# Issuing a tower kernel's scratch stores from ScalarE instead of SyncE

## The chip, the cores and the metric

The kernel runs on one core of one Trainium2 chip. The metric is the device time of one execution in microseconds (us); lower is better. Three executions of the kernel before took 903.04, 903.68 and 906.33 us, median 903.68.

## The reference

A batch of 2048 samples looks up 39 fields in 39 tables (32 numbers a row), giving `x` of 2048 x 39 x 32. Two layers combine fields pairwise for each of the 32 dimensions, the second with half of the first's outputs, and the result is summed over the dimensions. A three-layer tower with a few dense inputs ends in one number per sample. All of it is float32.

```
e = stack([tbl_f[ids[:, f]] for f in range(39)], axis=1)          # 2048 x 39 x 32
conv1 = einsum('bid,bjd,ijk->bkd', e, e, W1)                      # 128 outputs
hidden1, final1 = conv1[:, :64], conv1[:, 64:]
conv2 = einsum('bid,bjd,ijk->bkd', e, hidden1, W2)                # 128 outputs
z = sum(concatenate([final1, conv2], axis=1), axis=2)
h = relu(concatenate([z, dense_ctx], axis=1) @ W_top1 + b_top1)
y = relu(h @ W_top2 + b_top2) @ W_top3
```

## The kernel before, in words

The batch is cut into 16 tiles of 128 samples (`TILES`), each tile into 4 quarters (`QUARTERS`); the text numbers the quarters n = 4t + q from 0 to 63. Each engine has its own program, written out by hand, and meets the others at semaphores alone. An engine waits in its program's order: whatever stands behind a wait waits as well, and that holds for the DMAs that it issues.

**GpSimd** (line 260) gathers a tile's rows with 39 indirect DMAs, one for each field, into one of two buffers `x_rows`. It starts on tile t when tile t-2 has been turned and stored. The first 20 fields are part 0, the other 19 part 1 (`PARTS`), each with its own semaphore.

**SyncE** (line 206) does three things in one order. `store_x` (L216) writes a gathered part into a scratch tensor `x_fields` in HBM, field-major, with four DMAs, one for each quarter. `wrap_x` (L220) copies the first 20 fields behind the last, so that shifted windows of 39 fields can be read without a break. `load_arrays` (L233) loads for one quarter four arrays of 117 rows, each out of three shifted windows, with 12 DMAs; there are three sets of arrays, so loads of quarter n wait until the products of quarter n-3 have been summed. Ahead of the loads of quarter q = 2 SyncE waits for part 0 of the next tile and stores it; ahead of those of q = 3 it makes the copy and waits for part 1 of the next tile and stores it (`STORE_AT`).

**ScalarE** (line 347) copies three of a quarter's arrays into PSUM as factors (`hold`, an ACTIVATE at L349 into `held_ps`), squares one (`square`, L373), spreads the turned rows on a block diagonal (`spread_x`), and takes results out of PSUM: `take_gram` (two steps a quarter, four copies each), `take_z`, `take_top1`, `take_top2`, `take_y`. The order is written out per quarter in the loop at line 451; ScalarE holds factors one to two quarters ahead. It issues two small DMAs, the dense inputs (L352) and the result (L438), once for each pair of tiles.

**VectorE** (line 273) turns the gathered rows of a tile (`turn_x`, L281), makes the seven products of a quarter (`multiply`, L307, and L298 for the second product; there is one L298 for each quarter, so its n-th start tells where the kernel is) and turns the sums (`turn_hidden`, L315).

**TensorE** (line 501) sums the seven products of a quarter (L518), makes the two gram steps of the quarter before after the fourth and the seventh product (L536), the z step of the tile before in q = 1 (L546, L551), and after an odd tile, so in even tiles, the tower's steps in q = 2 and q = 3 (L565 to L584). A gram step writes both banks of `aux_ps`, and the next one has to wait until ScalarE has copied the last: this couples TensorE to the order of ScalarE's program closely.

## Time and profile before

| | |
|---|---|
| median of three executions | 903.68 us |
| the profiled execution's own time | 906.93 us |
| its span, first to last instruction | 904.8 us |
| mean granted TensorE clock | 0.962 |
| TensorE busy | 750.9 us (83%) |
| ScalarE busy | 615.5 us (68%) |
| VectorE busy | 609.6 us (67%) |
| GpSimd busy | 589.8 us (65%) |
| DMA | 153.89 MB, mean 170 GB/s |

The profile is of one execution of its own, with 2.1 us outside its span. Busy time leaves out waits, register work and the issue of DMAs, so SyncE has none at all, and a DMA issued by ScalarE doesn't count as busy either. A time in a timeline is measured from the first instruction. The name of a queue (SPq, ACTq) marks instructions of a sequencer, as the issue of a DMA. A share is over all stages; what decides at each stage is the wait that ends last there.

### The profile page before, as it was taken

The page shows a single profiled execution, that of the slowest core. Times are in us where ns is not written, and L with a number is a line of the kernel's source. Part 1 is how long each engine was busy: PE and PEld are TensorE (multiplying, and loading weights), DVE is VectorE, ACT ScalarE, POOL GpSimd, SP SyncE. Part 2 cuts the span into 40 slices and gives each one's busy share as a digit, 9 for nine tenths or more (in the row PEclk, how much of TensorE's full clock was granted, in tenths as well). Part 3 has the DMA queues.
Part 4 walks back from the last instruction along what each step waited for, and adds up shares of the span by engine and source line. Part 5 has one row for each costly group of instructions (what it writes and reads, how often), then busy time and mean ns, then how long its engine had stood idle before and what let it go on. Part 6 is the DMA issues. An engine that isn't in the chain of part 4 may idle for free.

```text
span 904.8 us, 25667 instructions
## 1 busy us (share of the span) xinstructions
PE 750.9 (83%) x10784; PEld 512.6 (57%) x10784; DVE 609.6 (67%) x550; ACT 615.5 (68%) x1002; POOL 589.8 (65%) x628
## 2 busy tenths in 40 slices
PE   0005298796999899999998999989989999889977
PEld 0002156464675667676665767566757666656756
DVE  2016397685679587887687777966887778776720
ACT  0003386784789678888878777867877787867851
POOL 6777777777777777777777777777777777400000
PEclk9999689898999999999999999999999999989988
DMA  5257686887788778888888888877887788865500
GB/s 160 43 98 157 149 210 159 210 181 181 166 197 217 177 176 189 201 204 196 193 191 209 198 186 194 200 183 178 189 222 177 195 192 195 189 178 135 123 1 1
DMA packets 146790, 153.89 MB, mean 170 GB/s; under 512 B 105138, under 2 KB 116004, under 8 KB 146292
## 3 DMA queue, kind: packets, MB, share of 16 engines
q1 hardware_dynamic: 126436, 141.86, 62.9%
q0 software_dynamic: 19968, 10.26, 9.2%
q8 instruction: 85, 1.39, 0.7%
q14 instruction: 29, 0.24, 0.1%
q10 hardware_dynamic: 272, 0.14, 0.1%
HBM read 141.94 MB, written 15.47 MB: 174 GB/s over the span
## 4 chain that ended last, share of the span: by engine, by line
POOL 65%; issue 21%; PE 10%; DMA 1%; ACT 1%; SPq 1%; POOLq 0%; ACTq 0%
POOL x_rows L267 65%; PE hidden_ps L518 4%; PE aux_ps L536 2%; PE aux_ps L551 1%; PE aux_ps L576 1%; PE aux_ps L546 1%; SPq L216 1%; DMA array<-x_fields 1%; DMA x_rows<-in_tbl,ids_sb 0%; PE aux_ps L565 0%; ACT gram_x L349 0%; PE aux_ps L566 0%; ACT gram_h L349 0%; DMA ids_sb<-in_ids 0%; PE aux_ps L584 0%
## 5 line engine op out<-in xcount | busy, mean ns | idle before, releaser
L267 POOL DMA_INDIRECT x_rows<-in_tbl,ids_sb x624 | 589.6, 945 | 192.5 <-issue 189.9
L307 DVE TENSOR_TENSOR array<-held_ps,array 117x1024 f32<-117x1024 f32 x256 | 302.0, 1214 | 50.6 <-ACT held_ps L349 44.7
L349 ACT ACTIVATE held_ps<-array 117x1024 f32<-117x1024 f32 x192 | 196.2, 1022 | 157.7 <-DMA array<-x_fields 149.3
L518 PE MATMUL hidden_ps<-pairs,w_pair 117*32 117x256 f32 (+1 forms) x3072 | 206.3, 399 | 72.3 <-DVE pairs L307 67.2
L518 PE MATMUL hidden_ps<-array,w_pair 117*32 117x256 f32 x4096 | 248.8, 383 | 1.0 <-issue 1.0
L307 DVE TENSOR_TENSOR pairs<-held_ps,array 117x1024 f32<-117x1024 f32 x128 | 154.5, 1207 | 125.4 <-DMA array<-x_fields 85.2
L536 PE MATMUL aux_ps<-x_diag,hx 64*128 64x80 f32 x2048 | 149.9, 288 | 65.9 <-ACT gram_x L349 42.4
L536 PEld LDWEIGHTS aux_ps<-x_diag,hx 64*128 64x128 f32 x2048 | 130.2, 195 | 120.6 <-ACT gram_x L349 56.0
L518 PEld LDWEIGHTS hidden_ps<-array,w_pair 117*32 117x32 f32 x4096 | 126.0, 110 | 87.4 <-issue 6.6
L518 PEld LDWEIGHTS hidden_ps<-pairs,w_pair 117*32 117x32 f32 (+1 forms) x3072 | 96.3, 114 | 139.6 <-issue 83.5
L349 ACT ACTIVATE gram_h<-aux_ps 64x320 f32<-64x320 f32 x256 | 110.2, 430 | 38.7 <-PE aux_ps L536 31.7
L349 ACT ACTIVATE gram_x<-aux_ps 64x320 f32<-64x320 f32 x256 | 111.0, 433 | 3.0
L349 ACT ACTIVATE x_diag<-hx 32x640 f32<-32x640 f32 x128 | 102.0, 797 | 2.3
L298 DVE TENSOR_TENSOR pairs<-held_ps,array 39x1024 f32<-39x1024 f32 x64 | 77.8, 1216 | 31.8 <-DMA array<-x_fields 29.6
L551 PE MATMUL aux_ps<-gram_h,w_second 128*128 128x128 f32 x640 | 76.0, 278 | 0.0
L551 PEld LDWEIGHTS aux_ps<-gram_h,w_second 128*128 128x128 f32 x640 | 73.0, 192 | 2.9 <-issue 2.9
L373 ACT ACTIVATE pairs<-array 39x1024 f32<-39x1024 f32 x64 | 67.1, 1048 | 0.8
L281 DVE STREAM_TRANSPOSE hx<-x_rows 128x1248 f32<-128x1248 f32 x16 | 37.8, 2364 | 38.6 <-DMA x_rows<-in_tbl,ids_sb 38.6
L315 DVE STREAM_TRANSPOSE hx<-hidden_ps 128x512 f32<-128x512 f32 x64 | 45.2, 706 | 8.9 <-PE hidden_ps L518 8.9
L546 PE MATMUL aux_ps<-gram_x,w_final 128*64 128x128 f32 x640 | 40.6, 284 | 4.7 <-ACT gram_x L349 4.0
L546 PEld LDWEIGHTS aux_ps<-gram_x,w_final 128*64 128x64 f32 x640 | 37.0, 142 | 11.6 <-ACT gram_x L349 10.5
L418 ACT ACTIVATE top<-aux_ps,bias 128x256 f32<-128x256 f32 x48 | 20.1, 472 | 23.7 <-PE aux_ps L576 12.4
(23 smaller groups left out, 158.7 us busy)
## 6 DMA issues: line engine op xcount, KB each, us to landing
array<-x_fields SPq DMA_DIRECT2D x768, 156.0 KB
x_rows<-in_tbl,ids_sb POOLq DMA_INDIRECT x624
x_fields<-x_rows SPq DMA_DIRECT2D x64, 80.0 KB
x_fields<-x_fields SPq DMA_DIRECT2D x16, 320.0 KB
x_fields<-x_rows SPq DMA_DIRECT2D x64, 76.0 KB
w_second<-in_w_pairs SPq DMA_DIRECT2D x1, 1280.0 KB
w_final<-in_w_final SPq DMA_DIRECT2D x1, 640.0 KB
wt<-in_w_top SPq DMA_DIRECT2D x1, 512.0 KB
```

The source lines that it names most:

```text
L267: pool.indirect_dma_start(out=x_rows[p][:, f * DIM:(f + 1) * DIM], out_offset=None, in_=tables[f], in_offset=bass.IndirectOffsetOnAxis(ap= ...
L281: nc.vector.transpose(hx[p][:, :, HID:HID + FIELDS].rearrange("p (q l) f -> p f l q", q=QUARTERS), x_rows[p][:].rearrange("p (f l q) -> p ...
L298: nc.vector.tensor_tensor(bufs[into][0:FIELDS, :], factor[0:FIELDS, :], bufs[1][SHIFTED:SHIFTED + FIELDS, :], ALU.mult).then_inc(products, 1)
L307: nc.vector.tensor_tensor(bufs[into][0:rows, :], factor[0:rows, :], bufs[sbuf_m][0:rows, :], ALU.mult).then_inc(products, 1)
L315: nc.vector.transpose(out, hidden_ps[n % 2][:].rearrange("p (h l d) -> p h l d", h=KHALVES, d=DIM))\
L349: return nc.scalar.activation(out, in_, ACT.Copy)
L373: nc.scalar.activation(bufs[PRODUCTS[REST][2]][SHIFTED:SHIFTED + FIELDS, :], bufs[0][0:FIELDS, :], ACT.Square).then_inc(squared, 1)
L418: last = nc.scalar.activation(out[:, m, :], bank[:, k * WIDE:(k + 1) * WIDE], ACT.Relu, bias=bias[:, m:m + 1])
L518: last = nc.tensor.matmul(hidden_ps[n % 2][KTILE * g:KTILE * (g + 1), h * half:(h + 1) * half], w_pair[0:rows, c, h * KTILE:(h + 1) * KTIL ...
L536: last = nc.tensor.matmul(aux_ps[r][:, k * GCOLS:(k + 1) * GCOLS], hx[t % 2][rows, block, :], x_diag[rows, block, :, :, :].rearrange("p g ...
L546: last = nc.tensor.matmul(bank[HID * half:HID * (half + 1), 0:TILE], w_final[:, f, :], gram_x[:, f, :], start=f < 2, stop=f >= HALF_F - 2)
L551: last = nc.tensor.matmul(bank[:, 0:TILE], w_second[:, f, :], gram_h[:, f, :], start=f == 0, stop=f == HALF_F - 1)
```

## The change

The stores of gathered rows and the copy in the scratch are issued by ScalarE; SyncE keeps the loads of ids, constants and arrays. For tiles 1 to 4 (`GATHER_BOUND = 4`, tested as t < 4 with t the tile before) `store_x(t+1, 0)` stands at the end of ScalarE's q = 1, and the copy and `store_x(t+1, 1)` stand in q = 2, behind both gram steps and the spread and ahead of the holds of the next tile. For later tiles `store_x(t+1, 0)` stands at the end of q = 0 and the copy and `store_x(t+1, 1)` at the end of q = 1. The stores of part 1 have a semaphore for each quarter, and each quarter's loads wait for theirs alone. For tiles 1 to 4 VectorE turns the sums of quarter n-2 ahead of the tile's `turn_x`. The ids of all tiles come with two DMAs at the start. One start-up copy of ScalarE (L442) stands behind tile 0's stores.

```diff
-STORE_AT = (2, 3)
+GATHER_BOUND = 4
...
-        ids_sb = [sb(f"ids_sb{p}", [TILE, FIELDS], I32) for p in range(2)]
+        ids_sb = sb("ids_sb", [TILE, TILES * FIELDS], I32)
...
+        stored = [sem(f"x_twice_stored{p}") for p in range(2)]
+        stored_once = [[sem(f"x_once_stored{p}_{q}") for q in range(QUARTERS)] for p in range(2)]
...
             def load_arrays(t, q):
                 n = t * QUARTERS + q
+                sp.wait_ge(stored_once[t % 2][q], 16 * (t // 2 + 1))
                 if q == 0:
-                    sp.wait_ge(stored[t % 2][1], STORED * (t // 2 + 1))
                     sp.wait_ge(wrapped[t % 2], 16 * (t // 2 + 1))
...
-            store_x(0, 0)
-            wrap_x(0)
-            store_x(0, 1)
-            load_ids(2)
             for t in range(TILES):
                 for q in range(QUARTERS):
-                    if q == STORE_AT[0] and t + 1 < TILES:
-                        store_x(t + 1, 0)
-                    if q == STORE_AT[1] and t + 1 < TILES:
-                        wrap_x(t + 1)
-                        store_x(t + 1, 1)
-                        if t + 3 < TILES:
-                            load_ids(t + 3)
                     load_arrays(t, q)
...
+                gather_bound = q == 0 and 0 < t <= GATHER_BOUND
+                if gather_bound:
+                    turn_hidden(turned)
                 if q == 0:
                     turn_x(t)
...
-                    if c == HIDDEN_TURN_AT[q] and turned >= 0:
+                    if c == HIDDEN_TURN_AT[q] and turned >= 0 and not gather_bound:
                         turn_hidden(turned)
...
+            def store_x(t, k):
+                f, fields = PARTS[k]
+                act.wait_ge(gathered[t % 2][k], 16 * fields * (t // 2 + 1))
+                for q in range(QUARTERS):
+                    rows = x_rows[t % 2][q::QUARTERS, f * DIM:(f + fields) * DIM].rearrange("b (f d) -> b f d", d=DIM)
+                    to = x_fields[t][f:f + fields, q * QCOLS:(q + 1) * QCOLS].rearrange("f (b d) -> b f d", d=DIM)
+                    act.dma_start(to, rows).then_inc(stored_once[t % 2][q] if k else stored[t % 2], 16)
+
+            def wrap_x(t):
+                act.wait_ge(stored[t % 2], STORED * (t // 2 + 1))
+                act.dma_start(x_fields[t][FIELDS:XROWS, :].rearrange("f (q c) -> (f q) c", q=QUARTERS),
...
             load_ctx(0)
+            store_x(0, 0)
+            wrap_x(0)
+            store_x(0, 1)
             act.wait_ge(cleared, 1)
...
+                elif q == 2 and t < GATHER_BOUND:
+                    hold(ahead, 2)
+                    spread_x(t, 1, (0, 1))
+                    if t and t % PAIR == 0:
+                        take_top1(t - 1)
+                    take_gram(n - 1, 0)
+                    take_gram(n - 1, 1)
+                    spread_x(t, 1, (2, 3))
+                    wrap_x(t + 1)
+                    store_x(t + 1, 1)
+                    hold(ahead + 1, 0)
+                    square(ahead + 1)
+                    hold(ahead + 1, 1)
...
+                if t + 1 < TILES:
+                    if q == (1 if t < GATHER_BOUND else 0):
+                        store_x(t + 1, 0)
+                    if q == 1 and t >= GATHER_BOUND:
+                        wrap_x(t + 1)
+                        store_x(t + 1, 1)
```

## Rows read from the trace of the kernel before

**Rows 1.** The page's groups of instructions: GpSimd's gathers, busy and idle.
```profile
L267 POOL DMA_INDIRECT x_rows<-in_tbl,ids_sb x624 | 589.6, 945 | 192.5 <-issue 189.9
```

**Rows 2.** Chain that ended last, 781 to 803 us: start, length in us, what.
```profile
781.59 4.44 DMA x_rows<-in_tbl,ids_sb
...
786.05 0.60 SPq L216
...
789.03 3.03 SPq L216
...
792.10 1.26 SPq L233
...
793.82 5.16 DMA array<-x_fields
...
799.00 1.03 ACT held_ps L349
```

**Rows 3.** Waits of SyncE's queue, whole span: us in total, times, longest.
```profile
SPq L216 <- DMA x_rows<-in_tbl,ids_sb: 127.2, 17, 22.2
```

**Rows 4.** Timeline of SyncE, tiles 0 and 1: start, length, instruction, count.
```profile
53.38 2.65 SPq L216 DMA_DIRECT2D x_fields<-x_rows  x4
...
57.99 1.98 SPq L233 DMA_DIRECT2D array<-x_fields  x5
...
82.49 2.66 SPq L216 DMA_DIRECT2D x_fields<-x_rows  x4
85.19 6.01 SPq L233 DMA_DIRECT2D array<-x_fields  x12
91.24 0.54 SPq L220 DMA_DIRECT2D x_fields<-x_fields  x1
102.01 2.65 SPq L216 DMA_DIRECT2D x_fields<-x_rows  x4
```

**Rows 5.** Timeline of VectorE: second product of quarters 0, 4, 16 and 60.
```profile
68.69 1.22 DVE L298 TENSOR_TENSOR pairs<-held_ps,array 39x1024 f32<-39x1024 f32 x1 [1.64 <-DMA array<-x_fields]
...
127.04 1.22 DVE L298 TENSOR_TENSOR pairs<-held_ps,array 39x1024 f32<-39x1024 f32 x1
...
280.26 1.22 DVE L298 TENSOR_TENSOR pairs<-held_ps,array 39x1024 f32<-39x1024 f32 x1
...
815.48 1.22 DVE L298 TENSOR_TENSOR pairs<-held_ps,array 39x1024 f32<-39x1024 f32 x1
```

**Rows 6.** Timeline of ScalarE: z of tile 12; quarters 2 of tiles 13 and 14.
```profile
749.98 0.28 ACT L349 ACTIVATE z<-aux_ps 128x128 f32<-128x128 f32 x1 [3.09 <-PE aux_ps L551]
...
806.65 1.01 ACT L349 ACTIVATE held_ps<-array 117x1024 f32<-117x1024 f32 x1
...
813.17 1.03 ACT L349 ACTIVATE held_ps<-array 117x1024 f32<-117x1024 f32 x1
```

**Rows 7.** Timeline of TensorE: gram steps late for ScalarE's copy, idle before.
```profile
764.80 1.12 PE L536 MATMUL aux_ps<-x_diag,hx 64*128 64x80 f32 x16 [1.65 <-ACT gram_x L349]
...
802.94 2.00 PE L536 MATMUL aux_ps<-x_diag,hx 64*128 64x80 f32 x16 [2.97 <-ACT gram_x L349]
```

**Rows 8.** Busy times in windows: us, PE, PEld, DVE, ACT, POOL, clock, DMA share, GB/s.
```profile
324.00:375.00 51.00, 50.86 (x753) 34.49 (x755) 37.76 (x35) 40.02 (x66) 38.49 (x42) 1.00 0.80 185
762.00:811.00 49.00, 42.10 (x595) 28.68 (x587) 38.00 (x35) 36.35 (x59) 15.65 (x17) 0.93 0.78 198
811.00:860.00 49.00, 48.86 (x715) 33.08 (x713) 35.33 (x33) 38.19 (x65) 0.00 (x0) 1.00 0.49 120
```

**Rows 9.** All 128 stores on SyncE's queue: duration in ns, least/median/most.
```profile
L216 SPq DMA_DIRECT2D x_fields<-x_rows x128: 587/642/4977, 29.6 to 789.0; - x128
```

**Rows 10.** Timeline of SyncE around the stores of tile 15's part 0.
```profile
742.53 25.60 SPq L233 DMA_DIRECT2D array<-x_fields  x36
768.18 10.86 SPq L216 DMA_DIRECT2D x_fields<-x_rows  x4
779.08 6.20 SPq L233 DMA_DIRECT2D array<-x_fields  x12
```

**Rows 11.** Timeline of ScalarE's small DMA beside its copies, quarter 2 of tile 12.
```profile
711.65 0.47 ACT L418 ACTIVATE top<-aux_ps,bias 128x256 f32<-128x256 f32 x1 [0.52 <-PE aux_ps L566]
711.66 0.32 ACTq L352 DMA_DIRECT2D z_ctx<-in_dense_t  x1
712.02 0.47 ACT L418 ACTIVATE top<-aux_ps,bias 128x256 f32<-128x256 f32 x1
```

More of the change, by code:

```diff
@@ L173, in dlrm_tower @@
         consts = sem("consts_loaded")
-        ids_loaded = [sem(f"ids_loaded{p}") for p in range(2)]
+        ids_loaded = [sem("first_ids_loaded"), sem("other_ids_loaded")]
         gathered = [[sem(f"gathered{p}_part{k}") for k in range(len(PARTS))] for p in range(2)]
-        stored = [[sem(f"x_stored{p}_part{k}") for k in range(len(PARTS))] for p in range(2)]
+        stored = [sem(f"x_twice_stored{p}") for p in range(2)]
+        stored_once = [[sem(f"x_once_stored{p}_{q}") for q in range(QUARTERS)] for p in range(2)]
         wrapped = [sem(f"x_wrapped{p}") for p in range(2)]
@@ L235, in load_arrays @@
                           .then_inc(loaded[n % SETS][m], 16)
-            for t in range(2):
-                load_ids(t)
+            for part, cols in enumerate((slice(0, FIELDS), slice(FIELDS, TILES * FIELDS))):
+                sp.dma_start(ids_sb[:, cols], ids[:, cols]).then_inc(ids_loaded[part], 16)
             for dst, src in CONSTS:
                 sp.dma_start(dst, src).then_inc(consts, 16)
-            store_x(0, 0)
-            wrap_x(0)
-            store_x(0, 1)
-            load_ids(2)
             for t in range(TILES):
                 for q in range(QUARTERS):
-                    if q == STORE_AT[0] and t + 1 < TILES:
-                        store_x(t + 1, 0)
-                    if q == STORE_AT[1] and t + 1 < TILES:
-                        wrap_x(t + 1)
-                        store_x(t + 1, 1)
-                        if t + 3 < TILES:
-                            load_ids(t + 3)
                     load_arrays(t, q)
@@ L262, in _ @@
                     pool.wait_ge(x_turned, t - 1)
-                    for k in range(len(PARTS)):
-                        pool.wait_ge(stored[p][k], STORED * (t // 2))
-                pool.wait_ge(ids_loaded[p], 16 * (t // 2 + 1))
+                    pool.wait_ge(stored[p], STORED * (t // 2))
+                    for q in range(QUARTERS):
+                        pool.wait_ge(stored_once[p][q], 16 * (t // 2))
+                pool.wait_ge(ids_loaded[int(t > 0)], 16)
                 for f in range(FIELDS):
@@ L471, in _ @@
                     take_gram(n - 1, 1)
+                elif q == 2 and t < GATHER_BOUND:
[11 more added lines that the diff above has]
+                    hold(ahead + 1, 1)
+                elif q == 3 and t < GATHER_BOUND:
+                    if t and t % PAIR == 0:
+                        take_top2(t - 1)
+                        take_y(t - 1)
+                    take_gram(n - 1, 0)
+                    take_gram(n - 1, 1)
+                    hold(ahead, 2)
+                    hold(ahead + 1, 0)
+                    square(ahead + 1)
+                    hold(ahead + 1, 1)
                 elif q == 2:
@@ L647, in lay_out @@
         .reshape(TILES, QUARTERS, GRAM_STEPS, SIDES, GBLOCKS, SGROUPS, FIELDS)
-        .transpose(0, 3, 5, 2, 4, 1, 6).reshape(BATCH, FIELDS),
+        .transpose(3, 5, 2, 4, 1, 0, 6).reshape(TILE, TILES * FIELDS),
         "w1_pairs": pairs,
```

19 lines of the change are left out of this document (4 added, 15 removed).

## The prediction

> **What bounds the kernel now.** I read the chain of work that ended last first. Up to 781.6 us it is GpSimd alone: 624 gathers, 945 ns each and 0.3 us between them, 1.249 us a gather, 48.7 us a tile, with no wait for another engine [rows 1]. The change takes nothing off a gather, so the last one lands at 786.0 us in either kernel [rows 2]. What can move is how soon the kernel can end after that. Of the span of 904.8 us, 118.8 lie behind 786.0.
>
> The same chain shows what follows there: four stores by SyncE, 786.05 to 792.06, then an array load whose data land at 799.0, where ScalarE has stood waiting for them [rows 2]. That load is not of tile 15, which was just stored, but of quarter 59, tile 14's last: SyncE had it behind its wait for the gather. The waits of SyncE's queue show 127.2 us in 17 such waits [rows 3]. In tile 1 it is plain: the loads of quarter 2 go out at 85.19, behind the stores at 82.49, and those of quarter 3 after 102.01, though tile 0's data had been in the scratch since 58 us, when the first loads began [rows 4]. So the kernel is locked to the gathers with a lag: the second product of tile 15 starts at 815.48 [rows 5], 29.4 us after the last gather has landed, and 89.3 us before the end.
>
> The windows show what is idle beside it. In an odd tile TensorE is full (50.86 of 51 us), in an even one it has 6.9 us idle of 49 [rows 8]; each odd window also holds the tower's last steps. Of those 6.9 us, 2.97 are a gram step late for a copy of ScalarE, which was itself waiting for the array load at 799.0 [rows 2, 7]. VectorE's 38 us a tile don't bind.
>
> **Part one: the wait leaves SyncE.** Loads of q = 2 and q = 3 go out when their set is free. *At tile 1:* quarter 2's loads go out right behind quarter 1's, and quarter 3's wait for quarter 0's sums and no longer for a gather. The first loads of tile 1 then set the pace: part 1 has landed at 102.0, the four stores take 2.65, the first of them lands some 2.0 us after its issue (in tile 0 the last was issued by 56.0 and the loads began at 57.99), so the first loads go out at about 104.6 [rows 4]. From the first load to the tile's second product it took 10.7 us in tile 0 (57.99 to 68.69); I take 9 to 11, so 114 to 116 instead of 127.04 [rows 4, 5]: 11 to 13 us gained at tile 1. *At tile 15*, if nothing but the gather binds: landing 786.0; stores on ScalarE 2.65 (788.7); then ScalarE's own order from the hold of quarter 59 to the first hold of tile 15 takes 6.5 us (806.65 to 813.17), and the second product comes 2.3 us later, at 797.5 [rows 5, 6]. By the loads: first store landed 788.6, three loads 1.1, landing 5.2 as at 793.82, so 794.9 for the first array and no later than the other way [rows 2]. That is the floor: 815.5 - 797.5 = 18.0 us less.
>
> **Part two: ScalarE takes nine issues a tile.** Eight stores at a median of 642 ns and a copy at 0.54 make 5.7 us a tile [rows 4, 9]. They aren't busy time, but everything behind them in ScalarE's program waits: holds, and copies of gram steps for which TensorE waits. ScalarE is busy 36 to 40 us of 49 to 51 [rows 8], so 5.7 fit, and what counts is the place. (a) Part 0, end of q = 0, 2.6 us: next comes the z step, for which ScalarE waits 3.09 us anyway [rows 6]. Free. (b) The copy and part 1, end of q = 1, 3.2 us: behind it stand a hold, a spread, a hold, a square and then the copy of a gram step, and there TensorE is late already without them, by 1.65 us in tile 13 [rows 7]. In an odd tile I charge all of it, less 0.9 us, since an issue runs while copies that stand ahead of it are under way (a DMA that stands behind two copies was issued at 711.66, as the first of them began) [rows 11]: 2.3 us. In an even tile the tower's step of TensorE covers most; 1.0 us, an estimate between 0 and 3.2. Together +3.3 a pair of tiles. Bounds: from below 0, if issues hide under running copies throughout; nothing excludes a small gain, but I see no row for one. From above, the four stores that took 10.86 us on SyncE, behind a burst of array loads [rows 10]: 8.2 us over the 2.65, in each of two places a tile. ScalarE's issue falls beside such a burst as well, since loads of quarter n+3 and the end of ScalarE's quarter n both follow TensorE's quarter n. I take the values of an empty queue because ScalarE's ring holds no array loads, and keep the other end for the range.
>
> The Trainium skill, "Perfetto Trace Analysis", section "DMA Instruction — HWDGE (DVE, Sync)", has the descriptor generator as one block, locked by the sequencer that uses it. By that rule a store of ScalarE could stand behind each of SyncE's issues in a burst; the trace of before has no large DMA on ScalarE's queue beside one, and cannot show it.
>
> **Part three: the first tiles.** For tiles 1 to 4 the wait for the gather stands in ScalarE's q = 2, ahead of the holds of the next tile but with q = 2's grams done, and the turning of sums stands ahead of `turn_x`: TensorE can finish the old tile meanwhile, apart from q = 3's grams, which stand behind the holds. ScalarE's path around a tile there is 38 busy, 5.7 of issues and 5 or so of waits for TensorE, close to 49: the lag gained at tile 1 stays, and I lose nothing and add nothing: 12 us ahead at tile 4, where the second product was at 280.26 [rows 5].
>
> **Small parts.** The wait for one quarter's store instead of four saves up to 2.0 us once, at tile 0, and later tiles don't inherit it, as the gather binds. One load of ids before the first gather is as large as before; the second, 300 KB, is needed 49 us later. The start-up copy behind tile 0's stores takes 0.9 us at 56, before arrays land. Reuse of `x_rows`: the second product comes behind the tile's turning, 29.4 us after the last gather has landed, while the gathers that overwrite the buffer start only when the next tile's have been issued, some 44 us after that landing (48.7 less the 4.4 that it took to land); if this cover of some 15 us went, GpSimd would wait and each further us would cost one. All of these: 0.
>
> **The sum.** A pair of tiles took (815.48 - 280.26) / 5.5 = 97.3 us [rows 5]. Less the 3.0 that the late load cost TensorE, plus 3.3 for ScalarE's issues: 97.6, practically the gathers' own 97.4. So the 12 us of tile 4 shrink by 5.5 x 0.3 = 1.6, to 10.4, and some part of the remaining 7.6 down to the floor of 18.0 may come. I take 11.5. Against the profiled execution: 906.9 - 11.5 = 895.4. That one stands 3.3 us over the median of three; from 903.7 it is 892.2. I say 892. This case's own range is 885 (the floor) to 899.
>
> **Rivals.** *Slower: ScalarE becomes the bound.* Place: the stores at the end of q = 1, then of q = 0. Price: if four stores take 5 to 8 us instead of 2.6, q = 1 costs 2.4 to 5.4 more in every tile, 4.8 to 10.8 a pair, or 26 to 59 us over 5.5 pairs, against 12 gained. It decides from 2.2 us over a pair: from there the gain is gone. A middle case, 6 a pair, gives 903.7 + 33 - 11.5 = 925; nearer the point where it decides, 912. For it: the row of 10.86 us, and that TensorE is already late for ScalarE [rows 7, 10]. Against it: in tile 0 and for most parts 1 the same stores took 2.65 [rows 4], and a ring of its own. *The gain is used up.* Pairs of 99 to 99.5 instead of 97.6 cost 8 to 10 us: 900 to 902. The same rows, half the size. *The wait only changes hands.* ScalarE stops for the gather where SyncE did, with its grams behind it, and the lag stays near 29 us: 903. Against it: for tiles 5 on ScalarE comes to its wait at about the time when the part has landed, and what stands behind it is nearer to the new tile's products. *Only bandwidth counts.* The Trainium skill, "DMA: Bandwidth & Descriptors", section "Issuing engines are not separate DMA queues", says that issuing from several engines saves only the sequencer's time. Landing times in my sum are the old ones, so this leaves it; the 127 us of waits in the queue's order are what I count on [rows 3].
>
> **How the numbers follow.** Gain near the sum or better: 0.57. Used up or the wait changed hands: 0.20, of which a third falls over the line of 0.5% (4.5 us, about what a measurement of this kernel can tell from no change). Slower: 0.23, some of it within 0.5%. So faster 0.63, same 0.17, slower 0.20. Range 884 to 912: the floor less 2 us, the rivals up to where ScalarE's extra is 3.7 a pair (903.7 - 12 + 20).
>
> **What would show it.** Right: GpSimd without waits up to 782; array loads of quarter 2 right behind quarter 1's and of quarter 3 well before 102 us; second products of tile 1 near 115 and of tile 15 near 804; SyncE's waits all for TensorE or stores; ScalarE's stores at 0.6 to 0.7 us each; pairs of 97 to 98 us. Wrong: stores of several us on ScalarE's queue, TensorE idle for `gram_x` in every quarter behind them, pairs over 99.5, the chain through ScalarE's queue instead of GpSimd.

## The result, and the profile after

The kernel after takes 985.94 us, median of three (985.65 to 988.64), against 903.68: a ratio of 1.0914, 95% interval 1.0886 to 1.0943. The forecast was 892.0 in a range of 884 to 912; it missed in sign, and by 74 us beyond its range. The profiled execution has a span of 984.0 us against 904.8, and a mean granted TensorE clock of 0.922 against 0.962. Some executions of one and the same kernel take up to 3.4% longer than its others at a lower granted clock, so ratios below are of the faster executions alone, medians are of all of them, and what is read from a trace belongs to its one execution, whose time the table gives.

The first lines of the page, and its group for the gathers:

```profile
span 984.0 us, 25713 instructions
...
PE 777.7 (79%) x10784; PEld 525.2 (53%) x10784; DVE 612.3 (62%) x550; ACT 616.4 (63%) x1002; POOL 589.5 (60%) x628
...
L242 POOL DMA_INDIRECT x_rows<-in_tbl,ids_sb x624 | 589.3, 944 | 244.0 <-issue 185.3
```

ScalarE, VectorE and GpSimd did the same work in the same time as before. TensorE's same 10784 matmuls took 27 us more, as more of them ran at half clock. GpSimd's gathers cost what they did [rows 1], but the engine now stood idle for 244.0 us ahead of them instead of 192.5: it waits for buffers that VectorE hasn't turned (40.9 us) and that haven't been stored, and the last gather was issued at 832.7 instead of 781.6. So the bound of before is no bound any more.

The second product of quarters 4, 16 and 60, on VectorE's timeline (to be held against [rows 5], which have 127.04, 280.26 and 815.48):

```profile
121.36 1.22 DVE L273 TENSOR_TENSOR pairs<-held_ps,array 39x1024 f32<-39x1024 f32 x1 [1.28 <-DMA array<-x_fields]
...
313.99 1.22 DVE L273 TENSOR_TENSOR pairs<-held_ps,array 39x1024 f32<-39x1024 f32 x1 [1.11 <-DMA array<-x_fields]
...
896.12 1.22 DVE L273 TENSOR_TENSOR pairs<-held_ps,array 39x1024 f32<-39x1024 f32 x1 [0.97 <-DMA array<-x_fields]
```

Three readings split the loss. At tile 1 the kernel is 5.7 us ahead. At tile 4 it is 33.7 us behind. From tile 4 to tile 15 it takes 582.1 us instead of 535.2, that is 105.8 us a pair of tiles instead of 97.3, and loses another 46.9. The tail is 1.4 us shorter. Together: 33.7 + 46.9 - 1.4 = 79.2, the difference of the two spans.

**What a boundary between early tiles looks like now.** ScalarE's timeline, start of tile 3 (start, length, instruction; in brackets the wait ahead of it):

```profile
233.41 0.55 ACTq L342 DMA_DIRECT2D x_fields<-x_fields  x1
234.00 0.66 ACTq L338 DMA_DIRECT2D x_fields<-x_rows  x1
...
242.60 1.03 ACT L327 ACTIVATE held_ps<-array 117x1024 f32<-117x1024 f32 x1 [6.32 <-DMA array<-x_fields]
```

and TensorE's in the same place:

```profile
249.47 1.01 PE L608 MATMUL aux_ps<-top,wt 128*1 128x256 f32 x2 [9.92 <-ACT top L410]
```

The last gather of tile 3 had been issued at 196.8 us; the store stands in ScalarE's program behind both gram steps of q = 2, so it went out at 234. Then come a store, a load, the first hold, and TensorE, which waits for what ScalarE does behind those holds, stands for 9.9 us. Tile 1's boundary is the same: the part landed at 102, its first store was issued at 107.33, and TensorE then stood for 10.49 us.

**What a later pair looks like.** Windows of tiles 9 and 10, from the second product of tile 9 to that of tile 11, before and then after (columns: window, length, then busy time and instructions of PE, PEld, DVE, ACT and POOL, granted clock, DMA share, GB/s):

```profile
521.50:618.30 96.80, 92.11 (x1324) 62.69 (x1324) 75.25 (x69) 75.58 (x123) 73.02 (x79) 0.96 0.84 194
577.00:681.00 104.00, 94.76 (x1344) 63.96 (x1344) 75.54 (x68) 76.62 (x125) 73.03 (x78) 0.95 0.74 181
```

TensorE has 9.2 us idle here instead of 4.7, and is busy 2.7 us longer. The chain that ended last can be followed from 327 us on; seven of the boundaries of tiles 5 to 15 have a stretch like this, one of them with the copy in the place of the store (start, length, what):

```profile
616.99 0.12 ACTq L342
...
617.15 3.28 DMA x_fields<-x_rows
620.45 0.30 SPq L218
...
621.22 4.80 DMA array<-x_fields
626.05 1.03 ACT held_ps L327
...
629.99 2.00 PE aux_ps L560 x16
632.00 5.48 PE hidden_ps L542 x64
```

ScalarE issues the copy and the store, the store takes 3.28 us to land, SyncE has stood waiting for it, its load takes 4.80 us, ScalarE has stood waiting for that, and TensorE for ScalarE: 9 us from the store to a hold. This hold is the new tile's first, and behind it in ScalarE's q = 2 stands the copy of a gram step, without which TensorE, still in the old tile, stands idle for 6.10 us until 629.99. The waits, whole span (total, times, longest):

```profile
ACT held_ps L327 <- DMA array<-x_fields: 85.5, 35, 7.2
PE aux_ps L560 <- ACT gram_x L327: 76.0, 16, 10.5
ACT held_ps L327 <- issue: 47.9, 16, 5.6
POOL x_rows L242 <- DVE hx L256: 40.9, 9, 7.6
```

and the first two in the kernel before:

```profile
ACT held_ps L349 <- DMA array<-x_fields: 149.3, 51, 59.7
PE aux_ps L536 <- ACT gram_x L349: 42.4, 17, 7.6
```

So TensorE waits 76.0 us for ScalarE's gram copies in 16 places, one a tile, where before it waited 42.4 in 17. ScalarE's waits for late loads have not grown: without the one wait of 59.7 at the start, before has 89.6 us of them against 85.5. There the kernel was paced by the gathers anyway; now nothing else paces it. New are 47.9 us for ScalarE's own issues, and GpSimd's waits for buffers that weren't turned.

### The profile page after: what moved, and what is told of

It reads as the page before. It is cut to its first block, busy times and chain, and to the rows that moved or that the text cites. A ratio compares the mean times of both kernels' runs of the same rounds, so it can differ in the third digit from the quotient of the medians.

```text
span 984.0 us, 25713 instructions
## 1 busy us (share of the span) xinstructions
PE 777.7 (79%) x10784; PEld 525.2 (53%) x10784; DVE 612.3 (62%) x550; ACT 616.4 (63%) x1002; POOL 589.5 (60%) x628
## 4 chain that ended last, share of the span: by engine, by line
PE 29%; ACT 13%; DMA 9%; issue 8%; ACTq 4%; DVE 3%; SPq 1%; DVEq 0%
PE hidden_ps L542 14%; PE aux_ps L560 7%; DMA array<-x_fields 7%; ACT held_ps L327 4%; ACTq L338 4%; ACT gram_x L327 3%; PE aux_ps L600 3%; ACT gram_h L327 3%; ACT x_diag L327 2%; DMA x_fields<-x_rows 2%; PE aux_ps L575 2%; SPq L218 1%; PE aux_ps L570 1%; DVE array L282 1%; DVE pairs L273 1%
## 5 line engine op out<-in xcount | busy, mean ns | idle before, releaser
L242 POOL DMA_INDIRECT x_rows<-in_tbl,ids_sb x624 | 589.3, 944 | 244.0 <-issue 185.3
L327 ACT ACTIVATE held_ps<-array 117x1024 f32<-117x1024 f32 x192 | 196.2, 1022 | 177.1 <-DMA array<-x_fields 85.5
L542 PE MATMUL hidden_ps<-pairs,w_pair 117*32 117x256 f32 (+1 forms) x3072 | 214.5, 412 | 68.1 <-DVE pairs L282 64.3
L542 PE MATMUL hidden_ps<-array,w_pair 117*32 117x256 f32 x4096 | 259.4, 395 | 0.1
L560 PE MATMUL aux_ps<-x_diag,hx 64*128 64x80 f32 x2048 | 157.9, 298 | 118.6 <-ACT gram_x L327 76.0
L560 PEld LDWEIGHTS aux_ps<-x_diag,hx 64*128 64x128 f32 x2048 | 137.8, 205 | 174.5 <-ACT gram_x L327 90.8
L542 PEld LDWEIGHTS hidden_ps<-array,w_pair 117*32 117x32 f32 x4096 | 129.5, 114 | 95.2 <-issue 19.7
```

What stands on the lines that cost most here:

```text
L242: pool.indirect_dma_start(out=x_rows[p][:, f * DIM:(f + 1) * DIM], out_offset=None, in_=tables[f], in_offset=bass.IndirectOffsetOnAxis(ap= ...
L327: return nc.scalar.activation(out, in_, ACT.Copy)
L542: last = nc.tensor.matmul(hidden_ps[n % 2][KTILE * g:KTILE * (g + 1), h * half:(h + 1) * half], w_pair[0:rows, c, h * KTILE:(h + 1) * KTIL ...
L560: last = nc.tensor.matmul(aux_ps[r][:, k * GCOLS:(k + 1) * GCOLS], hx[t % 2][rows, block, :], x_diag[rows, block, :, :, :].rearrange("p g ...
```

## The experiments

Two theories stood behind the first result. **I, the issues**: ScalarE's nine issues a tile are long, because the DMA engines are full when they come, and they hold up holds and copies. **P, the place**: the stores stand so late in ScalarE's order that the chain of store, load and hold ends last. The runs add or move one at a time. Where a run has "spare" DMAs, it adds DMAs of the same size and form whose result nobody reads. The medians stand against 903 to 906 us for the kernel before on the same chip. "Traced" is the execution that the trace is of; "tile 4" and "tile 15" are the times of their first quarter's second product in it, and "pair" is the time between the two, over 5.5.

| run | us | ratio, 95% interval | traced | tile 4 | tile 15 | pair |
|---|---|---|---|---|---|---|
| before | 903.68 |  | 906.93 | 280.3 | 815.5 | 97.3 |
| after | 985.94 | 1.0914 (1.0886 to 1.0943) | 985.94 | 314.0 | 896.1 | 105.8 |
| dummy_issues | 954.57 | 1.0504 (1.0434 to 1.0574) | 965.62 | 289.7 | 873.7 | 106.2 |
| no_early_order | 947.23 | 1.0368 (1.0293 to 1.0443) | 952.35 | 279.0 | 862.7 | 106.1 |
| stores_a_quarter_sooner | 935.92 | 1.0261 (1.0193 to 1.0328) | 939.75 | 274.9 | 849.5 | 104.5 |
| sp_stores_later | 897.97 | 0.9909 (0.9878 to 0.994) | 903.37 | 270.2 | 813.2 | 98.7 |
| spares_on_sync | 946.88 | none | 945.70 | 284.4 | 855.2 | 103.8 |
| dummy_part0 | 906.83 | 1.0004 (0.9985 to 1.0023) | 909.94 | 279.2 | 819.3 | 98.2 |
| dummy_part1 | 944.82 | 1.0396 (1.0325 to 1.0468) | 969.09 | 284.9 | 875.9 | 107.5 |
| spare_part1_stores | 918.65 | 1.0138 (1.0064 to 1.0213) | 913.06 | 289.4 | 822.8 | 97.0 |
| spare_copy | 902.72 | 0.9995 (0.998 to 1.0009) | 904.23 | 278.3 | 813.2 | 97.3 |
| early_order_alone | 909.19 | 1.0038 (1.001 to 1.0066) | 908.21 | 295.7 | 818.4 | 95.0 |
| early_holds_late_stores | 943.61 | 1.0469 (1.0405 to 1.0533) | 936.60 | 281.4 | 846.8 | 102.8 |
| part0_on_scalar | 971.19 | 1.0741 (1.0723 to 1.0759) | 973.70 | 287.8 | 882.2 | 108.1 |
| part1_on_scalar | 931.51 | 1.032 (1.0285 to 1.0356) | 928.92 | 273.4 | 840.6 | 103.1 |
| part1_after_z | 919.71 | 1.0139 (1.0114 to 1.0164) | 925.28 | 277.3 | 833.8 | 101.2 |
| sp_quarter_semaphores | 889.88 | 0.985 (0.9832 to 0.9867) | 888.08 | 267.6 | 800.5 | 96.9 |

### The issues alone, beside the kernel before

**dummy_issues**: before, with nine spare DMAs a tile on ScalarE.

```diff
+                if t + 1 < TILES:
+                    if q == 0:
+                        if t == 0:
+                            act.wait_ge(consts, 16 * len(CONSTS))
+                        spare_store(t, 0)
+                    if q == 1:
+                        spare_wrap(t)
+                        spare_store(t, 1)
```

> The kernel before, with SyncE storing as it did, and beside it nine DMAs of the same shapes that ScalarE issues in each of 15 tiles, at the ends of q = 0 (four) and q = 1 (a copy and four), into spare scratch that nothing reads. It prices ScalarE's issues, and the extra traffic, by themselves. If the 82 us come from the time that the issues take on ScalarE (theory I), some 47 us of them (582 against 535 us from tile 4 to tile 15) should come back here: about 945 to 955 us. If they come from where the real stores stand, late in a chain of store, load and hold (theory P), the issues alone cost little: 904 to 915 us.

954.57, at the upper end of what I gives. All of before's own stores are still SyncE's, so no place has changed; the issues (and their traffic) cost by themselves.

### The change without its early order

**no_early_order**: after, with the stores in the late tiles' places throughout.

```diff
-GATHER_BOUND = 4
+GATHER_BOUND = 0
```

> The changed kernel with GATHER_BOUND = 0, so that tiles 1 to 4 are stored and held in the order of the later tiles. The second product of tile 4 came at 314 us instead of 280. Theory P: the special order is the worst case of storing late, since the stores stand directly ahead of the holds that need them; without it 25 to 35 us come back: 950 to 960 us. Theory I: the number of issues is the same, so little comes back: 975 to 986 us.

947.23, a little under P's range. The second product of tile 4 comes at 278.98 instead of 313.99:

```profile
278.98 1.22 DVE L273 TENSOR_TENSOR pairs<-held_ps,array 39x1024 f32<-39x1024 f32 x1 [1.51 <-DMA array<-x_fields]
```

35.0 us of the loss belong to the early order. The pairs stay at 106.1 in this execution, which is 5 us over the median and 20 over the shortest of its kernel (932.78), so the late loss is another thing. From tile 5 on its program is that of after, as is early_holds_late_stores' (pair 102.8). It takes both theories.

### Stores sooner, stores later

**stores_a_quarter_sooner**: no_early_order, with each store a quarter ahead of its place (tile 1's keep theirs).

```diff
-                if t + 1 < TILES:
-                    if q == (1 if t < GATHER_BOUND else 0):
-                        store_x(t + 1, 0)
-                    if q == 1 and t >= GATHER_BOUND:
-                        wrap_x(t + 1)
-                        store_x(t + 1, 1)
+                if q == 0 and t == 0:
+                    store_x(1, 0)
+                if q == 3 and t + 2 < TILES:
+                    store_x(t + 2, 0)
+                if q == (1 if t == 0 else 0) and t + 1 < TILES:
+                    wrap_x(t + 1)
+                    store_x(t + 1, 1)
```

> The changed kernel with all of ScalarE's stores one quarter sooner: part 0 at the end of q = 3 of the tile two before, the copy and part 1 at the end of q = 0 of the tile before, no special order for the first tiles. The same nine issues on the same engine. Theory P: the chain of store, load and hold gets a quarter of slack, a pair of tiles falls from 105.8 to 97 to 99 us, and the time to 895 to 920 us. Theory I: a pair stays near 105, and only the early tiles' part comes back: 945 to 960 us.

935.92, between the two and so no verdict by itself; the pair, 104.5, is where I had it. ScalarE's waits for late loads fall from 68.9 us (no_early_order) to 18.6, but there is a new loss, the line of the stores (least, median and longest issue in ns) and ScalarE's waits:

```profile
L338 ACTq DMA_DIRECT2D x_fields<-x_rows x128: 584/671/8425, 29.2 to 830.7; - x128
```

```profile
ACT held_ps L327 <- issue: 106.9, 25, 10.6
```

A single issue takes up to 8.4 us, and ScalarE's holds stand 106.9 us behind issues, against 63.4 in no_early_order. Sooner is worse for the issues.

**sp_stores_later**: before, with SyncE's waits for the gathers moved behind the old tile's loads.

```diff
-                    if q == STORE_AT[0] and t + 1 < TILES:
+                    if q == 3 and t + 1 < TILES:
                         store_x(t + 1, 0)
-                    if q == STORE_AT[1] and t + 1 < TILES:
+                    load_arrays(t, q)
+                    if q == 3 and t + 1 < TILES:
                         wrap_x(t + 1)
                         store_x(t + 1, 1)
...
-                    load_arrays(t, q)
```

> The kernel before with SyncE still issuing all stores, but part 0 ahead of the loads of q = 3 instead of q = 2, and the copy and part 1 behind the loads of q = 3 instead of ahead of them. So no load of the old tile waits for a gather, and nothing is added to ScalarE. If the lock of the loads on the gathers costs what the prediction said (up to 18 us at tile 15), 886 to 896 us; if the old lag was set by something else (TensorE and ScalarE at their own pace), 900 to 906 us; if storing part 1 right ahead of the next tile's loads makes the same late chain as in the changed kernel, over 910 us.

897.97, ratio 0.9909. It takes the wait off the old tile's loads, as the change meant to, with no issue on ScalarE. At tile 4 it is 10.1 us ahead, but by tile 15 only 2.3:

```profile
747.26 6.45 SPq L216 DMA_DIRECT2D x_fields<-x_rows  x4
...
756.65 25.15 SPq L233 DMA_DIRECT2D array<-x_fields  x36
```

From the first store of part 1 to the first load of the new tile are 9.4 us: four issues that take 6.45, then the landing of all four. The late chain can be had on SyncE as well.

### The same spare DMAs on SyncE

**spares_on_sync**: dummy_issues, with the nine spare DMAs issued by SyncE behind the loads of q = 0 and q = 1.

```diff
                     load_arrays(t, q)
+                    if q == 0 and t + 1 < TILES:
+                        if t == 0:
+                            sp.wait_ge(consts, 16 * len(CONSTS))
+                        spare_store(t, 0)
+                    if q == 1 and t + 1 < TILES:
+                        spare_wrap(t)
+                        spare_store(t, 1)
```

> The kernel before plus the same nine spare DMAs a tile as dummy_issues, but issued by SyncE, behind the loads of q = 0 and of q = 1. Same traffic, nothing on ScalarE. If dummy_issues lost its 49 us to ScalarE's time, this stays near the kernel before: 903 to 915 us. If it lost them to the traffic of small packets, which both have, this comes out near 940 to 955 us.

946.88 (933.58 to 949.98), too spread out for a ratio. It was to show whether traffic alone costs anything, and it can't show that: on SyncE the spare DMAs also delay the loads that stand behind them, and the two can't be told apart here. The next runs help: five of the nine spare DMAs, 640 of their 944 KB, cost nothing in dummy_part0 and spare_copy.

### Which of the two places

**dummy_part0** and **dummy_part1**: dummy_issues with the four spares at the end of q = 0 alone, and with the five at the end of q = 1 alone.

> dummy_issues with only its four spare stores at the end of ScalarE's q = 0. The prediction called this place free, as ScalarE waits 3 us for the z step behind it. If that holds, 903 to 910 us. If four stores of 6 to 7 us behind a burst of array loads outlast that wait, 920 to 935 us.

> dummy_issues with only its copy and four spare stores at the end of ScalarE's q = 1. The prediction charged 3.3 us a pair of tiles here, 18 us in 5.5 pairs and some 25 in all: 920 to 930 us. If the issues hide under copies that are under way, 903 to 912 us. The two kernels together should give the 49 us of dummy_issues if the places don't interact.

906.83 and 944.82. The line of the spare issues in either:

```profile
L363 ACTq DMA_DIRECT2D spare<-w_second x60: 583/678/2670, 91.7 to 796.8; - x60
```

```profile
L363 ACTq DMA_DIRECT2D spare<-w_second x60: 607/942/8491, 117.8 to 864.7; - x60
```

In the first place nothing is over 2.7 us and nothing is lost: with issues this short, place (a) is as free as the prediction had it. In the second, groups of four take 2.9 to 12.3 us, and a hold stands behind them:

```profile
701.50 10.59 ACTq L363 DMA_DIRECT2D spare<-w_second  x2
...
712.19 1.03 ACT L353 ACTIVATE held_ps<-array 117x1024 f32<-117x1024 f32 x1 [10.92 <-issue]
```

The two places give 0.6 and 38.6 us, together 39 of dummy_issues' 49; the intervals of dummy_part1 and dummy_issues overlap, so the missing 10 prove nothing.

**spare_part1_stores** and **spare_copy** take that place apart: the four stores without the copy, and the copy without the stores.

```diff
                     if q == 1:
-                        spare_wrap(t)
                         spare_store(t, 1)
```

> dummy_part1 without its spare copy: four spare stores at the end of ScalarE's q = 1. They took 3 to 12 us there, 6.7 us on average. If ScalarE's blocked issue is what costs 39 us in dummy_part1, most of it stays: 930 to 945 us. If the copy's traffic does, 903 to 912 us.

> The kernel before with only the spare copy in the scratch (one DMA a tile, the end of q = 1) issued by ScalarE, without the four spare stores beside it. If it is the copy that cost dummy_part1 its 39 us (its traffic, or the wait and the late chain behind it), this takes 925 to 945 us. If it is the four stores that are blocked beside SyncE's loads, one issue of 0.5 to 2 us a tile is hidden and this stays at 903 to 909 us. If both are needed (copy and stores one behind the other, since spare stores alone gave 918.65 and lost it all in tiles 0 to 4), it stays at 903 to 909 too, and the excess over 918.65 belongs to the five issues together.

918.65, between its two ranges, and 902.72. The copy alone costs nothing: 0.9995, and ScalarE's holds wait behind an issue for 0.2 us in all. With the four stores alone they wait 32.0 us, with all five 83.0:

```profile
ACT held_ps L353 <- issue: 32.0, 10, 5.7
```

```profile
ACT held_ps L353 <- issue: 83.0, 15, 10.9
```

The stores alone lose only in tiles 0 to 4 (tile 4 at 289.4), where four of their five groups take 6.9 to 8.4 us; later they take 2.8 to 4.3 and the pair is 97.0. So it isn't the copy's 320 KB and it isn't the number of issues. What goes with the loss is how long the stores are blocked. A copy right ahead of them makes it worse; what else they meet was not varied. By how much each by itself in a later tile, these runs don't say, since a kernel that has slipped meets other traffic.

### The early order, alone and taken apart

**early_order_alone**: before, with the change's orders of ScalarE and VectorE for tiles 1 to 4, and the stores left on SyncE.

> The kernel before with only the special order of tiles 1 to 4 (ScalarE's holds of the next tile behind both gram steps, VectorE's turning of sums ahead of turn_x); SyncE stores as before. If the order in itself drains the engines at each of the four boundaries, tile 4's second product comes 10 to 35 us later than 280 us and, as the later tiles can't catch up, 915 to 940 us. If it costs only together with ScalarE storing behind the grams, it is 900 to 908 us here.

909.19, at the edge of the second range, though tile 4 is as late as the first had it: 295.70, 15.4 us late. Tile 15 comes at 818.41:

```profile
295.70 1.22 DVE L299 TENSOR_TENSOR pairs<-held_ps,array 39x1024 f32<-39x1024 f32 x1
```

The order costs time where it stands, and then nearly all comes back at 95.0 us a pair, 2.4 faster than the gathers. This is the pace of the engines when they aren't held by gathers, and the number to hold 105.8 against.

**early_holds_late_stores**: after, with the early order of holds and turning, but all stores in the later tiles' places.

```diff
                     spread_x(t, 1, (2, 3))
-                    wrap_x(t + 1)
-                    store_x(t + 1, 1)
                     hold(ahead + 1, 0)
...
-                    if q == (1 if t < GATHER_BOUND else 0):
+                    if q == 0:
                         store_x(t + 1, 0)
-                    if q == 1 and t >= GATHER_BOUND:
+                    if q == 1:
```

> The changed kernel with the special order of tiles 1 to 4 kept for holds, grams and VectorE, but ScalarE's stores in the later tiles' places (ends of q = 0 and q = 1). Second product of tile 4: 314 us in the changed kernel, 279 without the special order, 296 with that order alone and SyncE's stores. If standing behind the grams is what made the stores late, 285 to 298 us here and 945 to 960 us in all; if the order of the holds costs it whatever the stores do, 305 to 315 us and 970 to 985 us.

943.61, a little under the first range, with tile 4 at 281.43 in place of 313.99:

```profile
281.43 1.22 DVE L273 TENSOR_TENSOR pairs<-held_ps,array 39x1024 f32<-39x1024 f32 x1
```

So beside it the order of the holds costs 2.5 us, and 32.6 of the 35.0 come from where the stores stand. The edit moves both parts; at the two boundaries read above what is late is the copy and part 1's store, issued one right behind the other, behind the grams of q = 2 and directly ahead of the holds that need their data.

### One part on ScalarE, the other on SyncE

**part0_on_scalar**: no_early_order, with the copy and part 1 by SyncE ahead of the loads of q = 3.

> The changed kernel without the special first tiles, ScalarE storing part 0 alone, at the end of q = 0; SyncE makes the copy and stores part 1 ahead of the loads of q = 3, as before. The real traffic, no more. If the cost is where the copy and part 1 stand on ScalarE, one hold ahead of their use (the place), it is gone here: a pair at the gathers' 97.4 to 98.5 us, 900 to 912 us in all. If it is the 6 to 8 us that ScalarE's part 0 stores take beside a burst of loads (the issue), most of it stays: 103 us a pair, 935 us or more.

971.19 with a pair of 108.1, more than either theory gives: the run adds a wait of its own. SyncE's copy waits for ScalarE's stores of part 0, and the loads of q = 3 stand behind that copy, so ScalarE's holds wait for SyncE, which waits for ScalarE:

```profile
SPq L219 <- DMA x_fields<-x_rows: 181.2, 14, 20.2
...
ACT held_ps L344 <- DMA array<-x_fields: 141.4, 39, 21.2
```

So it can't price part 0's issues. It does say what a wait between two queues that store in turn can cost.

**part1_on_scalar**: no_early_order, with part 0 by SyncE ahead of the loads of q = 2, the copy and part 1 still ScalarE's at the end of q = 1.

```diff
...
+                    if q == 2 and t + 1 < TILES:
+                        store_x(t + 1, 0)
                     load_arrays(t, q)
...
-                    if q == (1 if t < GATHER_BOUND else 0):
-                        store_x(t + 1, 0)
-                    if q == 1 and t >= GATHER_BOUND:
+                if q == 1 and t + 1 < TILES:
                         wrap_x(t + 1)
                         store_x(t + 1, 1)
```

> The same the other way round: SyncE stores part 0 ahead of the loads of q = 2, ScalarE makes the copy and stores part 1 at the end of q = 1. The place: the late chain of store, load and hold stays, 102 to 106 us a pair, 930 to 950 us, with TensorE idle for 5 to 6 us ahead of one gram step in each tile and at half clock behind it. The issue: only 3.3 us a tile of issues are left on ScalarE, most under running copies: 97 to 99 us a pair, 900 to 915 us.

931.51, as P says. Its issues are short, and still TensorE waits for the gram copy once a tile:

```profile
L354 ACTq DMA_DIRECT2D x_fields<-x_rows x68: 604/663/1730, 29.3 to 829.7; - x68
```

```profile
PE aux_ps L573 <- ACT gram_x L343: 62.4, 17, 6.6
...
ACT held_ps L343 <- issue: 28.5, 15, 2.7
```

Pair 103.1, 8.1 over the free pace. The late chain and the issues are both in this: holds still stand 28.5 us behind issues. After has 105.8, with part 0's stores on ScalarE as well, which take 5 to 8.6 us per four in tiles 5 to 15. But the 2.7 between the two are not shown to be theirs: early_holds_late_stores, with the same program from tile 5 on, has 102.8, and the ratios of no_early_order (1.0368) and part1_on_scalar (1.032) have intervals that overlap.

**part1_after_z**: part1_on_scalar, with the copy and part 1 some 8 us sooner, behind the z step and ahead of the holds.

```diff
                     if t:
                         take_z(t - 1)
+                    if t + 1 < TILES:
+                        wrap_x(t + 1)
+                        store_x(t + 1, 1)
                     hold(ahead + 1, 0)
```

> part1_on_scalar with the copy and the stores of part 1 some 8 us sooner in ScalarE's q = 1: right behind the z step instead of at its end. SyncE stores part 0. The same five issues on ScalarE, nothing hidden under the z wait. The place: the loads of the next tile get the slack that they lacked, a pair of tiles falls from 103.1 to 97.5 to 99.5 us, 903 to 915 us in all. The issue: 103 us a pair or more, since the issues stand ahead of holds now, 930 us or more.

919.71, between the two. The same five issues with the same data, only sooner, give back 12 us. ScalarE's waits for late loads go from 78.2 us (46 times) to 28.1 (16 times):

```profile
ACT held_ps L343 <- issue: 65.5, 16, 13.1
...
ACT held_ps L343 <- DMA array<-x_fields: 28.1, 16, 6.5
```

and in their place stand 65.5 us behind issues. One place trades the late chain for exposed issues.

### What the change could have had

**sp_quarter_semaphores**: no_early_order, with all stores by SyncE (part 0 ahead of the loads of q = 3, the copy and part 1 behind them). It keeps a semaphore for each quarter of part 1 and the ids in two loads.

```diff
+                    if q == 3 and t + 1 < TILES:
+                        store_x(t + 1, 0)
                     load_arrays(t, q)
+                    if q == 3 and t + 1 < TILES:
+                        wrap_x(t + 1)
+                        store_x(t + 1, 1)
...
```

> sp_stores_later with the changed kernel's semaphores (a quarter's loads wait for that quarter's store alone) and its two loads of ids. In sp_stores_later a tile's first loads waited 9.4 us from the first part 1 store (747.3) to the first load (756.7), for all four to land. If that chain of store, load and hold sets the lag there too, 3 to 6 us of it go, in every tile that is locked to the gather: 890 to 895 us. If the lag is set elsewhere, 897 to 903 us, as without it.

889.88, ratio 0.985 (0.9832 to 0.9867): faster than both kernels. In the last tile the first load goes out 2.8 us after the first store of part 1, where sp_stores_later needed 9.4:

```profile
787.92 2.64 SPq L215 DMA_DIRECT2D x_fields<-x_rows  x4
790.68 9.43 SPq L232 DMA_DIRECT2D array<-x_fields  x15
```

```profile
800.54 1.22 DVE L295 TENSOR_TENSOR pairs<-held_ps,array 39x1024 f32<-39x1024 f32 x1 [1.19 <-DMA array<-x_fields]
```

The second product of tile 15 comes at 800.54, 3.0 us from the 797.5 that the prediction worked out as the floor.

## Why the prediction was wrong, by its own steps

**What bounds the kernel before: right.** It is locked to the gathers with a lag that SyncE's wait makes. Taking that wait away on SyncE brought tile 15 from 815.5 to 800.5 (sp_quarter_semaphores), and the free pace is 95.0 a pair (early_order_alone).

**Part one: right in kind, and soon overtaken.** In after the loads of tile 0's q = 2 go out at 65.4 and of q = 3 at 77.6. But tile 1's second product came at 121.4, not at 114 to 116, as part 1 was stored at 107.33 and not when it landed at 102. That is part three's fault already. A term was short too: the 2.0 us from store to landing were taken from the end of an issue; from its start a store of part 1 takes 3.1 us in the median in after. On SyncE the gain came as forecast: 12.7 us ahead at tile 4 (267.6, sp_quarter_semaphores), 15.0 at tile 15.

**Part two (a): right as a place, wrong as a price.** Short issues there are free (dummy_part0). In after they aren't short. ScalarE's queue and SyncE's around one such store:

```profile
603.43 0.91 ACTq L338 DMA_DIRECT2D x_fields<-x_rows  x1
...
604.36 3.80 ACTq L338 DMA_DIRECT2D x_fields<-x_rows  x1
...
608.58 1.03 ACT L327 ACTIVATE held_ps<-array 117x1024 f32<-117x1024 f32 x1 [3.08 <-issue]
```

```profile
598.47 6.29 SPq L218 DMA_DIRECT2D array<-x_fields  x12
```

The prediction had this row before its eyes, the 10.86 us of SyncE [rows 10], and said that ScalarE's issues fall beside such a burst too. It then took the other end "because ScalarE's ring holds no array loads". **This is the first step that failed.** The ring is no help: the 3.80 us issue began at 604.36, and SyncE had issued its last load of the burst by 604.76, so for 3.4 of the 3.8 us no issue of SyncE's was under way. The window over it shows the DMA engines full (share 0.97, second number from the end):

```profile
604.30:608.20 3.90, 3.90 (x47) 3.73 (x43) 2.06 (x2) 1.20 (x2) 2.99 (x4) 1.00 0.97 251
```

So what holds the issue is not another issue of SyncE's. That it is the full DMA engines, with the loads, gathers and ScalarE's own three stores ahead, fits the window but is argued: no run takes one of them away. The Trainium skill, "Perfetto Trace Analysis", section "DMA Instruction — HWDGE (DVE, Sync)", has the descriptor generator locked by the sequencer that uses it; this row isn't explained by that, since SyncE wasn't issuing for most of it. The Trainium skill, "DMA: Bandwidth & Descriptors", section "Issuing engines are not separate DMA queues", says that DMAs of all these engines run on the same 16 DMA engines; the window, full while ScalarE alone of the two was issuing, agrees. The prediction weighed this rule against its landing times only, and not against the price of an issue.

**Part two (b): the larger error, a thing left out.** For the copy and part 1 the sum charged ScalarE 3.3 us a pair for issuing. It followed the data only for the floor at tile 15, from the gather's landing on, and not from this place: the store's landing (3.28), SyncE's load (4.80) and the hold, 9 us behind a point that the kernel's order now fixes at the end of ScalarE's q = 1. Before, SyncE stored as soon as the gather landed. So the lag isn't shortened by the change from tile 5 on but made by it. Priced: the copy and part 1 in this place cost 8.1 us a pair over the free pace, chain and issues together (part1_on_scalar). All of after costs 10.8 over the free pace, or 8.5 over the gathers'; how much of that is part 0's long issues is open. The prediction's sum had 97.6 for a pair; it took 105.8.

**Part three: wrong.** "I lose nothing" looked at ScalarE's sum of work around a tile (about 49 us) and not at the order of events. With the copy and part 1's store behind q = 2's grams and directly ahead of the holds that need them, TensorE has run dry before the data are back: 35.0 us lost to tile 4, shown by no_early_order and early_holds_late_stores. The 12 us that were to be gained there are gone without this order too: no_early_order has tile 4 at 279.0 with ScalarE's stores, against 267.6 with SyncE's.

**Small parts: zero.** The kept buffers did not hold: GpSimd waits 40.9 us for VectorE's turning, as VectorE has fallen behind the gathers. The other terms were not priced. The order of the holds costs 2.5 us beside ScalarE's stores, 15 beside SyncE's (early_order_alone).

**The rivals.** "ScalarE becomes the bound" had its price right for later tiles (4.8 to 10.8 a pair; it was 8.5) and its place (the end of q = 1, then of q = 0) right. It took the 10.86 us row as its reason and did not have the late chain, and it still took off 11.5 us for the first tiles. With a chance of 0.23 and a range cut at 3.7 a pair, the forecast let the row that was nearest to the question count least.

**Open.** How the blocked time of one store splits between the copy ahead of it, SyncE's loads, the gathers and ScalarE's own stores ahead. The last are worth a run that spaces the stores out: in part 0's groups of tiles 5 to 15 in after the first store never takes over 0.61 us and the second at most 0.75 in nine of eleven; the long one is the third or fourth. How the late loss splits between chain and issues. What in dummy_issues and spares_on_sync is traffic. Several of these kernels spread over 10 to 32 us, so a pair holds to 2 to 4 us only; the order of part1_on_scalar, sp_quarter_semaphores and before rests on the ratios too.

## What to carry to other kernels

When a store that feeds a load is moved to another engine, follow the data and not only the issue: landing, load and first use (here 9 us) must fit between the place in that engine's order and the moment the consumer runs dry. Don't take a queue of one's own as an empty one: price an issue by the longest row beside the same burst. If a wait stands ahead of work that doesn't need it, move the wait behind that work on the same engine first, which here gave 0.9%, and 1.5% with a semaphore for each quarter, where moving it to another engine cost 3.7% to 9%.

## What the runs showed of the hardware

A store of ScalarE that comes between SyncE's loads can block its queue for up to 8.5 us (8.49 in dummy_part1; 8.43 in stores_a_quarter_sooner, with the DMA engines' share at 0.91), where its median is 0.67 to 0.94; on ScalarE all computing behind it waits as well.

A DMA is issued well ahead of its turn when nothing is waited for. The part 0 store stands behind four copies, and starts with the first of them:

```profile
97.84 0.43 ACT L327 ACTIVATE gram_h<-aux_ps 64x320 f32<-64x320 f32 x1 [3.54 <-PE aux_ps L560]
97.85 0.58 ACTq L338 DMA_DIRECT2D x_fields<-x_rows  x1
```

This fits that groups of 2.8 to 4.8 us cost nothing in either place (dummy_part0; later tiles of spare_part1_stores).

The longer gaps on TensorE are paid for again. Behind a gap of 6.10 us the granted clock is 0.50, the lower of its two levels (1.2 GHz), and a gram step takes nearly twice as long; behind one of 2.02 us it took what it takes without a gap. Three gram steps of after, and the window behind the long gap (last but two: the granted clock):

```profile
620.04 1.12 PE L560 MATMUL aux_ps<-x_diag,hx 64*128 64x80 f32 x16
...
629.99 2.00 PE L560 MATMUL aux_ps<-x_diag,hx 64*128 64x80 f32 x16 [6.10 <-ACT gram_x L327]
...
680.41 1.12 PE L560 MATMUL aux_ps<-x_diag,hx 64*128 64x80 f32 x16 [2.02 <-ACT gram_x L327]
```

```profile
629.90:635.60 5.70, 5.61 (x52) 3.56 (x56) 4.45 (x5) 3.43 (x7) 4.45 (x5) 0.50 0.88 224
```

Over the whole kernel TensorE is busy for 777.7 us instead of 750.9, 26.8 us more for the same matmuls; the other 52.4 us of the loss are idle time.
